# Two LayerNorms: normalising and tail copies by ScalarE activations instead of VectorE instructions

**Trace summary.** One profiled execution on the slowest core, in us unless ns is written; L12 is line 12 of the kernel. 1 busy time (PEld: TensorE's weight loads), 2 busy tenths in 40 slices (PEclk: granted clock), 3 DMA queues, 4 the chain that ended last, 5 costly groups with the idle time before them and its releaser, 6 DMA issues.

```text
span 1291.1 us, 23702 instructions
## 1 busy us (share of the span) xinstructions
PE 1036.6 (80%) x5564; PEld 859.6 (67%) x5565; DVE 770.6 (60%) x1861; ACT 574.6 (45%) x1157; POOL 534.8 (41%) x428
## 2 busy tenths in 40 slices
PE   3886977877778776343229999999999999999996
PEld 2444454535454535141229999999999999999996
DVE  2379997978797976564734544445444454444443
ACT  2365745554454535331414444444444444444442
POOL 0013246372727373847443333333333333433333
PEclk8986978786878777566559999999999999999999
DMA  3000102020303023432112332222222222322232
GB/s 96 13 13 2 35 27 60 21 66 1 86 0 86 0 73 141 129 152 71 52 37 39 45 44 43 43 43 43 43 43 43 43 43 43 45 41 43 44 46 29
DMA packets 73122, 63.45 MB, mean 49 GB/s; under 512 B 24747, under 2 KB 68727, under 8 KB 72439
## 3 DMA queue, kind: packets, MB, share of 16 engines
q0 software_dynamic: 31296, 25.68, 13.5%
q1 hardware_dynamic: 41783, 37.27, 9.8%
HBM read 30.15 MB, written 32.57 MB: 49 GB/s over the span
## 4 chain that ended last, share of the span: by engine, by line
PE 52%; DVE 20%; issue 12%; POOL 7%; DMA 4%; ACT 3%; SPq 1%; DVEq 0%; POOLq 0%; ACTq 0%
PE ps L590 18%; PE ps L614 11%; POOL slots L835 7%; PE ps L600 7%; PE ps L617 6%; DMA slots<-rows_s,posu 3%; DVE mixed_cols L918 3%; PE ps L438 2%; DVE wkv_cols L938 2%; DVE late_cols L975 2%; DVE late_cols L979 2%; DVE st L898 1%; PE ps L574 1%; DVE wkv_cols L945 1%; PE ps L618 1%
## 5 line engine op out<-in xcount | busy, mean ns | idle before, releaser
L878 POOL DMA_INDIRECT out_rows<-yb,ids x132 | 206.1, 1561 | 386.2 <-DMA out_rows<-yb,ids 251.8
L835 POOL DMA_INDIRECT slots<-rows_s,posu x128 | 194.9, 1522 | 168.7 <-issue 168.7
L1221 DVE SCALAR_TENSOR_TENSOR yb<-ps,xb,y_lo 128x192 f32<-128x192 f32 x132 | 55.2, 418 | 307.2 <-ACT y_lo L800 274.4
L812 ACT ACTIVATE midt_hi<-ps 128x384 fp32r<-128x384 f32 x264 | 115.4, 489 | 231.2 <-PE ps L600 231.2
L614 PE MATMUL ps<-w_s,midt_hi 128*128 x792 | 195.5, 355 | 1.5 <-DVE yb L1221 1.5
L438 PE MATMUL ps<-mixed_cols,late_cols 128*128 128x500 f32 x336 | 162.5, 639 | 26.4 <-DVE mixed_cols L930 25.1
L438 PEld LDWEIGHTS ps<-mixed_cols,late_cols 128*128 128x128 f32 x336 | 68.7, 211 | 111.5 <-issue 90.3
L1236 DVE TENSOR_TENSOR midt_lo<-ps,midt_hi 128x384 fp32r<-128x384 f32 x264 | 133.6, 548 | 0.0
L614 PEld LDWEIGHTS ps<-w_s,midt_hi 128*128 128x128 f32 x792 | 125.5, 189 | 3.9 <-issue 2.3
L617 PE MATMUL ps<-w_s,midt_lo 128*128 x792 | 125.5, 267 | 0.0
L617 PEld LDWEIGHTS ps<-w_s,midt_lo 128*128 128x128 f32 x792 | 125.3, 189 | 0.0
(11 more groups left out here) (178 smaller groups left out, 2136.9 us busy)
## 6 DMA issues: line engine op xcount, KB each, us to landing
xb<-slots SPq DMA_DIRECT2D x132, 98.0 KB, 1.9
out_rows<-late_cols SPq DMA_DIRECT2D x8, 750.0 KB
w_s<-in_w SPq DMA_DIRECT2D x4, 1152.0 KB, 8.7
late_cols<-in_x SPq DMA_DIRECT2D x9, 390.6 KB
w1b_hl<-in_w1b SPq DMA_DIRECT2D x4, 768.0 KB, 6.7
w1a_lo<-in_w1a SPq DMA_DIRECT2D x4, 768.0 KB, 11.7
out_rows<-yb,ids POOLq DMA_INDIRECT x132, 3.5
slots<-rows_s,posu POOLq DMA_INDIRECT x128, 4.4
```

The costliest lines, as they stand in the source:

```text
L812: act.activation(midt_hi[:, half * FC // 2:(half + 1) * FC // 2, :], ps[:, MT[half], 0:F // 2].rearrange("p (c m) -> p c m", m=128), ACT.C ...
L835: pool.indirect_dma_start(out=slots, out_offset=bass.IndirectOffsetOnAxis(posu[:, k, g:g + 1], 0), in_=xrow[:, k, g, :], in_offset=None, b ...
L878: pool.indirect_dma_start(out=out, out_offset=bass.IndirectOffsetOnAxis(ids[j % 2][:, 0:1], 0), in_=yb[j % 2][:, :], in_offset=None, bound ...
L1221: dve.scalar_tensor_tensor(yb[j % 2][:, :], ps[:, Y, C:2 * C], xb[j][:, WEIGHT:WEIGHT + 1], y_lo[:, :], ALU.mult, ALU.add).then_inc(e_y, 1)
```

**Old kernel.**

- measured time: 1293.34 us, median of 3
- span of the profiled execution: 1291.1 us
- TensorE matmul busy: 1036.6 us, 80%
- VectorE busy: 770.6 us, 60%
- ScalarE busy: 574.6 us, 45%
- GpSimd busy: 534.8 us, 41%
- TensorE clock granted, mean: 0.873
- first-LayerNorm normalisations, line 918: 64 instructions, 368 to 3579 ns, median 376
- second-LayerNorm normalisations, line 918: 64 instructions, 361 to 773 ns, median 373
- a tail copy, line 923: 0.43 us

**Task.**

```python
h = tok(x)                                   # frames, DFT power, mel, log, 192-wide projection
h = h + attn(_layernorm(h, axis=-1))         # RWKV time mixing and WKV scan over 500 frames
h = h + ffn(_layernorm(h, axis=-1))          # 8 experts, the top 2 by router score
def _layernorm(x, axis=-1, eps=1e-05):
    m = jnp.mean(x, axis=axis, keepdims=True)
    v = jnp.var(x, axis=axis, keepdims=True)
    return (x - m) / jnp.sqrt(v + eps)
```

**Patch.** Of the normalisation, VectorE keeps the small steps on 8 values per row (the square, the Newton step, the scale) and gets one more, the shift, minus mean times scale. ScalarE then writes scale times h plus shift, one activation for each of the 8 groups, and copies the tails. On ScalarE the second LayerNorm's work stands after the copy of `ks` and before the token copies of line 714, with the wait for `scattered[0]` in front of it. The first LayerNorm's stands after `clamped_exp("b")` and before the Sigmoid of line 730. VectorE no longer waits for `scattered[0]`.

```diff
+                    def row_norm(p, dst, tails, vec, steps, nw):
+
+                        after(act, vec, "shift", p)
+                        alone(act)
+                        for g in range(G):
+                            mm = act.activation(dst[:, g, 0:C], hslot(p, g), ACT.Identity,
+                                                scale=nw[:, 4, g:g + 1], bias=nw[:, 5, g:g + 1])
+                        mm.then_inc(steps.sem, 1)
+                        after(act, steps, "norm", p)
+
+                        act.activation(tails[:, :, :, :].rearrange("q t s c -> q s t c"),
+                                       dst[:, :, CA:C].rearrange("q (s t) c -> q s t c", s=2), ACT.Copy).then_inc(steps.sem, 1)
...
+                        if O:
+                            wait(act, scattered[0], 16 * G * o)
+                            row_norm(o, xrow[:, 0, :, HEAD:ROWLEN], tails2, att_vec, att_act, nw2)
                         if T:
                             before(act, att_vec, t - 2)
...
                         if R:
                             clamped_exp("b", r, b1_, 1.0, blockcols(neg_s, 2))
+                        if T:
+                            row_norm(t, xn, tails1, tok_vec, tok_act, nw1)
...
-                    def row_norm(p, dst, tails, mv, nw, steps, act_steps):
+                    def row_scale(p, mv, nw, steps, act_steps):
...
-                        for g in range(G):
-                            mm = dve.tensor_scalar(dst[:, g, 0:C], hslot(p, g), mv[:, g, 0:1], nw[:, 4, g:g + 1],
-                                                   ALU.subtract, ALU.mult)
-                        mm.then_inc(steps.sem, 1)
-                        after(dve, steps, "norm", p)
-
-                        dve.tensor_copy(tails[:, :, :, :].rearrange("q t s c -> q s t c"),
-                                        dst[:, :, CA:C].rearrange("q (s t) c -> q s t c", s=2)).then_inc(steps.sem, 1)
+                        dve.scalar_tensor_tensor(nw[:, 5, :], mv[:, :, 0], -1.0, nw[:, 4, :], ALU.mult, ALU.mult).then_inc(steps.sem, 1)
...
                         if O:
-                            wait(dve, scattered[0], 16 * G * o)
-                            row_norm(o, xrow[:, 0, :, HEAD:ROWLEN], tails2, mv2, nw2, att_vec, att_act)
+                            row_scale(o, mv2, nw2, att_vec, att_act)
...
                         if T:
-                            row_norm(t, xn, tails1, mv1, nw1, tok_vec, tok_act)
+                            row_scale(t, mv1, nw1, tok_vec, tok_act)
```

More of the change, by code:

```diff
@@ L134, in audio_tower @@
         tok_pe = Steps(sem("tok_pe"), "mel0 mel1 h0 h1 h2 h3 xt0 xt1 xt2")
-        tok_act = Steps(sem("tok_act"), "log0 log1 h0 h1 h2 h3 lnv rstd xt0 xt1 xt2")
-        tok_vec = Steps(sem("tok_vec"), "stats aggr var n1 n2 rstd norm tails")
+        tok_act = Steps(sem("tok_act"), "log0 log1 h0 h1 h2 h3 lnv rstd norm tails xt0 xt1 xt2")
+        tok_vec = Steps(sem("tok_vec"), "stats aggr var n1 n2 rstd shift")
         mix_pool = Steps(sem("mix_pool"), "diff")
@@ L146, in audio_tower @@
         att_pe = Steps(sem("att_pe"), "xt0 xt1 xt2 rh0 rh1 rh2 score")
-        att_vec = Steps(sem("att_vec"), "h0 h1 h2 h3 stats aggr var n1 n2 rstd norm tails")
-        att_act = Steps(sem("att_act"), "lnv rstd xt0 xt1 xt2 copy rh0 rh1 rh2 ex")
+        att_vec = Steps(sem("att_vec"), "h0 h1 h2 h3 stats aggr var n1 n2 rstd shift")
+        att_act = Steps(sem("att_act"), "lnv rstd norm tails xt0 xt1 xt2 copy rh0 rh1 rh2 ex")
         raw_k, raw_r = sem("raw_k"), sem("raw_r")
@@ L231, in audio_tower @@
             mv1 = sb(ctx, "mv1", [ROWS, G, 2])
-            nw1 = sb(ctx, "nw1", [ROWS, 5, G])
+            nw1 = sb(ctx, "nw1", [ROWS, 6, G])
             st2 = sb(ctx, "st2", [ROWS, G, 6])
             mv2 = sb(ctx, "mv2", [ROWS, G, 2])
-            nw2 = sb(ctx, "nw2", [ROWS, 5, G])
+            nw2 = sb(ctx, "nw2", [ROWS, 6, G])
             rh = diff
@@ L512, in body @@
                                 after(pe, rt_vec, "pos", o - 1)
-                            after(pe, att_vec, "tails", o)
+                            after(pe, att_act, "tails", o)
                             transposes(xrow[:, 0, :, HEAD:ROWLEN], tails2, att_pe, (3, 4, 5))
@@ L528, in body @@
                             after(pe, mix_act, "r", k)
-                            after(pe, tok_vec, "tails", t)
+                            after(pe, tok_act, "tails", t)
                             transposes(xn, tails1, tok_pe, (0, 1, 2))
@@ L720, in body @@
                         if O:
-                            after(act, att_vec, "norm", o)
+                            after(act, att_act, "norm", o)
                             wait(act, scattered[1], 16 * G * o)
@@ L1087, in body @@
                             after(dve, att_vec, "h3", o)
+                            after(dve, att_act, "norm", o - 1)
                             row_stats(o, st2, mv2, nw2, att_vec)
@@ L1110, in body @@
                             after(dve, tok_act, "h3", t)
+                            after(dve, tok_act, "norm", t - 1)
                             row_stats(t, st1, mv1, nw1, tok_vec)
```

**Outcome.** Change in run time: +1.1%.

The change makes the kernel slower: 1308.36 us, the median of four runs (1306.19 to 1309.28), against 1293.84 us of the kernel before beside it, a ratio of 1.0111 with a 95% interval of 1.0093 to 1.0130. That is 14.5 us more. The forecast was 1299 us, between 1290 and 1306.

What follows compares the result with a forecast made beforehand. One loop per turn, carried mostly by VectorE, was taken as the bound. Net 1.3 us in each of four turns (5.2), about +1.5 and -0.7 in two others, sum about +6 on 1293.3: 1299 us, range 1290 to 1306.

Steps and rivals of the forecast that it cites:

- The direction and the place: Whole kernel: slower by over 0.3% at chance 0.55; first normalisation moved falls into ScalarE's idle time, second has little slack.
- the length of the activation: ScalarE's normalisation, 192 columns with two operands: 0.28 to 0.36 us each, eight plus the tail copy 2.9 to 3.5 us.
- The delay of the logarithm: ScalarE's chain after the copy that waits for the second half of the scatters: reciprocal some 2.7 us later per turn.
- The way that decides a turn: One loop of scatters, landing, normalisations, WKV, routing, next scatter; mostly VectorE, which waits 1.80 us for ScalarE's reciprocal.
- What comes back: VectorE: Newton's first step misses GpSimd's product, 3.31 to about 1.7 to 2 us, 1.4 back; gating still meets GpSimd's difference.
- the way to the other side: GpSimd's difference comes after VectorE's gating, saving 2.4 us more; six turns at about -0.8 make 1288.5 us.
- The opening turns: Turns ahead of the one with the first WKV: they stay as they were, no change in time.
- the two behind them: The turn with the first WKV adds about 1.5 us; the next loses about 0.7, as VectorE was its limit.

**Why the prediction was wrong.**

The main cause of the 14.5 us is the first LayerNorm's normalisation on ScalarE. With it alone on ScalarE the kernel took 1308.12 us, 1.0124 of the kernel before (1.0107 to 1.0140); with the second LayerNorm's alone 1292.26 us, 1.0001 (0.9984 to 1.0018). It stands in a stretch of ScalarE without idle time, which runs from the copy that waits for the second half of the scatters to the reciprocal of WKV's denominator that VectorE needs, and ahead of the Sigmoid and the tails that TensorE needs for its transposes.

- **The direction and the place were right.** The prediction said that the second LayerNorm's move falls into ScalarE's idle time and gives nothing, and that the first one's pushes ScalarE's chain in each turn. Both were shown by moving one alone.
- **The step that failed is the length of the activation.** It was put at 0.28 to 0.36 us per group, scaled from copies of 384 columns without operands, hence 2.9 to 3.5 us for eight with the tail copy. The eight took 3.61 us and the tail copy 0.64, 4.25 us together. Each instruction is 0.532 us long with its two per-row operands and 0.347 as a plain copy, and eight plain copies take 2.12 us. With plain copies in place of the first LayerNorm's activations the kernel took 1298.06 us, 1.0033 of the kernel before. So 1.48 us in each of eight turns is worth (1.0111 - 1.0033) x 1293 = 10 us, give or take 3. The predicted eight, 2.2 to 2.9 us, lie between the two lengths tried, and so, as an estimate between these two times, would the kernel's time: 1299 to 1303 us, inside the range.
- **The delay of the logarithm** was put at 2.7 us per turn and was 3.4 to 3.9 us, from 10.4 to 10.9 us after the copy to 14.3.
- **The way that decides a turn** was taken to be the one through that logarithm and the reciprocal. In the middle turns the chain that ended last went another way, from the first LayerNorm's activations over the Sigmoid, TensorE's transposes and the router's products to the scores; VectorE, with the reciprocal, was ready 0.37 us earlier. Both ways start with the same 4.25 us on ScalarE.
- **What comes back** was put at 1.4 us from Newton's first step of the reciprocal, with the gating product behind it still disturbed by GpSimd. The first step gave 1.1 to 1.6 us, and in the middle turns the gating gave 2.4 as well (4.09 to 1.72 us), which the prediction had only as the way to the other side. Two things took that back. The scores now come no sooner than VectorE wants them, 23.3 us after the copy in each middle turn (before 22.4 to 23.4): TensorE starts its transposes later, and after a wait of 3.55 us instead of 1.40 the granted clock was 0.50, so that four transposes took 1.04 us instead of 0.59. And GpSimd's difference of neighbouring tokens, which waits for the scores too, then met the router's subtraction of eight numbers per row, which took 1.70 us instead of 0.17. Net it was 2.2 us per middle turn (9.0 in four) and not 1.3.
- **The collision moves, and its share isn't settled.** With the first LayerNorm alone on ScalarE the difference met the gating (4.09 us) and the subtraction stayed at 0.17 us in the middle turns; the time was the same. With the subtraction put behind the index instructions it took 0.38 to 0.48 us in the middle turns, and the kernel 1307.12 us, no measurable gain.
- **The opening turns** were put at nothing, and the two behind them at +1.5 and -0.7, 0.8 us in all. Up to the first slot numbers they cost 5.1 us. In the first of these turns the normalisation lies straight on the way from the variance to the transposes: 3.61 plus 0.64 us replace 2.41 plus 0.43, and the transposes start 5.9 us after the variance instead of 4.2. Where the rest comes from was not separated. This miss is as large as that of the four middle turns, 9.0 us for 5.2, and it has the same lever: with plain copies instead of the activations the two stretches were 1.8 and 3.5 us longer than before, not 5.1 and 9.0.
- Slope: with the first LayerNorm's eight activations done twice the kernel took 1334.43 us, 27 us more for 28.8 us of added work on ScalarE. In this place ScalarE had hardly any slack.

**What to carry to other kernels.**

The engine with the lower busy share may still be the one without a gap in the stretch that counts: ScalarE was busy 45% over the launch and had 0.68 us to spare in the stretch where 4.25 were put. Before moving work, look for a row of the same operands, not only of the same width; the per-row scale and bias made a short activation half as long again. Moving a wait can also make two engines meet that had missed each other, so the undisturbed lengths are what a move could save and not what it will.

**What was not expected of the hardware.**

An eight-number VectorE subtraction is held for up to 1.70 us by a GpSimd subtraction of 128x1500 beside it, and an addition of eight numbers per row in the middle turns, beside a GpSimd product, for 2.03 to 3.15 us (0.49 to 0.51 before). That addition is not what costs: with only the second LayerNorm on ScalarE it took 2.15 to 2.94 us, and the kernel was no slower. The max instructions beside the same GpSimd subtraction kept their length (eight in 0.65 us, as before without it), and so did the index instructions, at 0.16 us each, where they ran beside it. A longer wait of TensorE, 3.55 us instead of 1.40, came with a granted clock of 0.50 in the work that followed it, and the same twelve transposes took 2.76 us from first start to last end instead of 1.50. In the same turn before the change the clock fell 4 us after the first transpose, when the twelve were done. How much of the time this alone costs was not tried.
